# One transformer decoder block: cross attention, its finish and the routing in one block of code, and four expert groups in place of two

## The chip, the cores and the metric

The kernel runs on one core of a Trainium2 chip. The metric is the device time of one execution in microseconds (us), the median of three runs. A core has five engines with instruction streams of their own: TensorE (PE, with PEld for its weight loads), VectorE (DVE), ScalarE (ACT), GpSimd (POOL) and SyncE (SP), which meet in semaphores. A matrix product of float32 operands is two matmul instructions per call here.

## The reference, cut to what matters

```python
x = _layernorm(x + self_attention(x))            # 16 heads of 32, relative positions
x = _layernorm(x + _L0_xattn_ref(x, ctx_768, ...))
x = _layernorm(x + _L0_ffn_ref(x, ...))

def _L0_xattn_ref(x, context, ...):
    attn = jax.nn.softmax(einsum('bhqd,bhkd->bhqk', q, k) * scale, axis=-1)
    return einsum('bhqk,bhkd->bhqd', attn, v) @ Wo + bo

def _L0_ffn_ref(x, Wm, bm, expert_emb, W1, b1, W2, b2, Wo, bo):
    t = (x @ Wm + bm).reshape(bs * L_ * H, HD)   # 8 parts of 64 per token
    w = jax.nn.softmax(t @ expert_emb, axis=-1)
    topw, topi = jax.lax.top_k(w, K)             # 2 of 16 experts
    hmid = gelu(einsum('td,edi->tei', t, W1) + b1)
    eo = einsum('tei,eio->teo', hmid, W2) + b2
    return (eo[topi] * topw).sum(axis=1) @ Wo + bo
```

x is 8 x 512 x 512, the context 8 x 512 x 384, all float32.

## The kernel before

The program is a row of stages, each a block of its own that loads from HBM, computes, stores, and ends with every engine meeting: `project_relative`, `attend_relative`, `finish` (self), `project` (cross), then for each half of the batches (4 batches, 16 tiles of 128 tokens) `attend`, `finish` and `route`, then `run_experts` twice and `finish_mixture`.

`attend` (L855) works in quads: one token tile by one chunk of four heads, 4 quads to a tile, 64 to a stage. For a quad PE makes scores (L952), two heads' transposes (L966), the values product of the quad before (L982), the other two heads' transposes, and after a tile's last quad it spreads the inverse sums (L996). DVE negates the scores into SBUF (L1054), ACT takes the exponentials (L1022) two quads ahead, and ACT and DVE copy the transposes out of the two banks of ps_turned (L1030, L1068).

`finish` (L1112) is the output product (L1202), bias on POOL (L1189), residual sum, layer norm, transposes (L1213) and two stores by ACT: `out` (L1239), issued right behind the root of the batch after it, and `out_t` (L1253), behind the four copies. SP loads the residual of batch b+2 (L1167) when the store of batch b has landed. `route` (L1365) is the FFN input product (L1434), its bias, transposes (L1444), logits (L1456), the choice of two experts (L1534 to L1603, on DVE), ranks and counts (L1492), and the row of each token part in a table sorted by expert (L1632 to L1665). SP writes zeros over that table first (L1411).

Rows of one expert are padded to blocks of 512, so a group of experts' work has at most BLOCKS = (2 * COLUMNS * 128 + 16 * 511) // 512 + 1 blocks, and all of them are computed: 80 for 128 columns. `Dispatch` scatters tokens into the table by 256 indirect DMAs on POOL (L1695), for the first half beside the second `attend`, for the second beside the first `run_experts`. `Gather` (L1721) fetches the results by 256 more: the first half's beside the second `run_experts`, the second half's beside `finish_mixture`. In a block PE transposes (L1816), multiplies (L1828) and multiplies again (L1842), ACT applies gelu (L1875), DVE adds the bias (L1928).

`finish_mixture` goes through 32 tiles: DVE weighs and adds the two rows (L2074, L2082), PE transposes (L2008), ACT copies (L2037), PE multiplies the tile before (L2019), DVE adds the residual (L2089) and normalises (L2103), ACT takes the root (L2042). Only tiles of the second half wait for the gather.

## Time and profile before

| | |
|---|---|
| median of 3 runs | 4191.5 us (4188.91 to 4194.5) |
| the profiled execution | 4191.12 us, its span 4189.4 us |
| PE busy, granted clock (mean) | 3517.7 us, 84% of the span; 0.928 of full speed |
| DVE, ACT, POOL busy | 1904.7, 1558.7, 1080.4 us |
| moved by DMA | 703.94 MB |

The span is what the hardware profiler saw of one execution. Busy time is an average over stages with different limits, so a stage is read by itself. The granted clock is 1.00 at 2.4 GHz and 0.50 at 1.2 GHz; a value between is a mean.

### The profile page before, as it was taken

How to read it: one execution, taken by the hardware profiler on the slowest of the kernel's cores; microseconds unless marked ns; L12 is line 12 of the kernel's file. 1: busy time of each engine (PE TensorE's matmuls, PEld its weight loads, DVE VectorE, ACT ScalarE, POOL GpSimd, SP SyncE). 2: the span in 40 equal slices, each digit the busy share in tenths (PEclk: the TensorE clock that was granted, in tenths of full speed). 3: DMA queues.
4: the chain of work that ended last, by engine and by line, in shares of the span. 5: the costliest groups of instructions: out<-in, count | busy, mean ns of one | idle time of the engine just before them, and what ended most of it. 6: DMA issues, size and time to landing. Idle time of an engine off the chain costs nothing. (4 is left out here: it accounts for less than half of the span.)

```text
span 4189.4 us, 95678 instructions
## 1 busy us (share of the span) xinstructions
PE 3517.7 (84%) x37768; PEld 2191.5 (52%) x37776; DVE 1904.7 (45%) x4056; ACT 1558.7 (37%) x3397; POOL 1080.4 (26%) x1134
## 2 busy tenths in 40 slices
PE   8999979899899978799899774996776998997555
PEld 3333357677777744344566443664344775775222
DVE  0344446655566523000788347884354222222444
ACT  1333346555566501111788113884111222221000
POOL 0000000000000012000000102776205776776776
PEclk9999989999999989899899886998887998998887
DMA  5899976655566435533220453222444443554222
GB/s 181 324 398 387 394 263 250 221 228 200 196 244 224 169 134 176 176 139 123 75 72 17 153 207 122 71 73 74 163 161 129 136 136 109 135 136 118 69 80 61
DMA packets 376210, 703.94 MB, mean 168 GB/s; under 512 B 102928, under 2 KB 203440, under 8 KB 338480
## 3 DMA queue, kind: packets, MB, share of 16 engines
q1 hardware_dynamic: 267056, 560.33, 37.1%
q10 hardware_dynamic: 73856, 96.49, 6.5%
q0 software_dynamic: 34944, 42.01, 3.6%
q8 instruction: 270, 4.42, 0.4%
q14 instruction: 84, 0.69, 0.1%
HBM read 388.29 MB, written 310.38 MB: 167 GB/s over the span
## 5 line engine op out<-in xcount | busy, mean ns | idle before, releaser
L1695 POOL DMA_INDIRECT rows_in<-dispatch_tokens,moe_place x512 | 492.7, 962 | 182.6 <-issue 165.0
L1721 POOL DMA_INDIRECT moe_gathered<-rows_out,moe_place x512 | 491.7, 960 | 165.2 <-issue 165.2
L725 ACT ACTIVATE self_attend_probs<-self_attend_probs,self_attend_low 128x512 f32<-128x512 f32 x512 | 364.2, 714 | 172.6 <-DVE self_attend_low L790 172.6
L1022 ACT ACTIVATE cross_attend_probs<-cross_attend_probs,cross_attend_low 128x512 f32<-128x512 f32 x512 | 364.7, 714 | 123.3 <-DVE cross_attend_probs L1054 123.3
L790 DVE CUSTOM_DVE_ANT_0 self_attend_probs<-self_attend_ps_scores,self_attend_probs 128x512 f32<-128x512 f32 x512 | 329.6, 686 | 94.2 <-DMA self_attend_probs<-relative_scores 63.6
L1054 DVE TENSOR_SCALAR_CACHE_REDUCE cross_attend_probs<-cross_attend_ps_scores 128x512 f32<-128x512 f32 x512 | 331.4, 685 | 90.1 <-PE cross_attend_ps_scores L952 90.1
L1875 ACT ACTIVATE group_experts_middle<-group_experts_ps_middle 128x512 f32<-128x512 f32 x320 | 173.7, 595 | 486.0 <-PE group_experts_ps_middle L1828 483.2
L1842 PEld LDWEIGHTS group_experts_ps_result<-group_experts_second,group_experts_middle 128*128 128x128 f32 x2560 | 310.9, 192 | 75.6 <-issue 75.6
L612 PE MATMUL self_attend_ps_turned<-self_attend_ident,self_attend_probs 128*128 128x128 f32 x2048 | 281.7, 280 | 65.6 <-ACT self_attend_probs_t L732 49.1
L612 PEld LDWEIGHTS self_attend_ps_turned<-self_attend_ident,self_attend_probs 128*128 128x128 f32 x2048 | 220.5, 141 | 174.7 <-ACT self_attend_probs L725 105.6
L429 DVE COPY self_project_staging<-self_project_ps_rel 128x1024 f32<-128x1024 f32 x128 | 156.7, 1224 | 330.6 <-PE self_project_ps_rel L346 310.9
L1828 PE MATMUL group_experts_ps_middle<-group_experts_rows_t,group_experts_first 96*128 96x512 f32 x640 | 305.0, 599 | 0.0
L1842 PE MATMUL group_experts_ps_result<-group_experts_second,group_experts_middle 128*128 128x64 f32 x2560 | 303.1, 272 | 0.0
L966 PEld LDWEIGHTS cross_attend_ps_turned<-cross_attend_ident,cross_attend_probs 128*128 128x128 f32 x2048 | 221.4, 142 | 153.7 <-ACT cross_attend_probs L1022 95.5
L966 PE MATMUL cross_attend_ps_turned<-cross_attend_ident,cross_attend_probs 128*128 128x128 f32 x2048 | 279.8, 280 | 25.8 <-ACT cross_attend_probs_t L1030 23.1
L1928 DVE TENSOR_TENSOR group_experts_result<-group_experts_ps_result,group_experts_bias 128x256 f32<-128x256 f32 x160 | 67.9, 424 | 447.0 <-PE group_experts_ps_result L1842 447.0
L667 PE MATMUL self_attend_ps_turned<-self_attend_probs_t,self_attend_shifted_v 128*64 128x64 f32 x8192 | 256.5, 222 | 10.8 <-issue 10.7
L667 PEld LDWEIGHTS self_attend_ps_turned<-self_attend_probs_t,self_attend_shifted_v 128*64 128x64 f32 x8192 | 248.6, 136 | 28.3 <-issue 26.6
L201 POOL MEMSET self_finish_ident<- 128x128 f32 x1 | 0.2, 204 | 960.5 <-POOLq L47 960.5
L952 PE MATMUL cross_attend_ps_scores<-cross_attend_keys,cross_attend_queries 32*128 32x512 f32 x1024 | 175.3, 663 | 55.9 <-DMA cross_attend_keys<-k_t 54.4
L399 ACT ACTIVATE self_project_staging<-self_project_ps_rel 128x1024 f32<-128x1024 f32 x128 | 131.0, 1024 | 224.4 <-PE self_project_ps_rel L346 212.5
L801 DVE COPY self_attend_probs_t<-self_attend_ps_turned 128x512 f32<-128x512 f32 x256 | 176.2, 688 | 83.7 <-PE self_attend_ps_turned L612 69.9
(179 smaller groups left out, 5128.6 us busy)
## 6 DMA issues: line engine op xcount, KB each, us to landing
relative_scores<-self_project_staging SPq DMA_DIRECT2D x128, 1024.0 KB, 7.8
self_attend_probs<-relative_scores SPq DMA_DIRECT2D x128, 1024.0 KB
self_attend_shifted_v<-in_relative_v SPq DMA_DIRECT2D x16, 2096.0 KB
rows_in<-route_zeros SPq DMA_DIRECT2D x2, 10240.0 KB
group_experts_rows<-rows_in SPq DMA_DIRECT2D x160, 128.0 KB
rows_out<-group_experts_result ACTq DMA_DIRECT2D x160, 128.0 KB
group_experts_first<-in_w SPq DMA_DIRECT2D x160, 64.0 KB
group_experts_second<-in_w SPq DMA_DIRECT2D x160, 64.0 KB
```

Source lines behind the costliest of these rows:

```text
L612: last = nc.tensor.transpose(ps_turned[:, g % 2, t, :], probs[quad % RING][:, g, t * P:(t + 1) * P], ident[:, :])
L667: last = nc.tensor.matmul(turned_sums[2 * D_HEAD * lane:2 * D_HEAD * (lane + 1), n * 64:(n + 1) * 64], shifted_v[:, shift:shift + 2, :], p ...
L725: nc.scalar.activation(probs[quad % RING][:, g, :], probs[quad % RING][:, g, :], ACT.Exp, bias=low[:, quad % SETS, g:g + 1], scale=-1.0, a ...
L790: nc.vector.tensor_tensor_reduce(out=probs[quad % RING][:, g, :], in0=ps_scores[:, g, :], in1=probs[quad % RING][:, g, :], scale=-1.0, sca ...
L801: nc.vector.tensor_copy(probs_t[:, :, HEADS_PER_CHUNK * (quad % QUADS) + g, 0:BLOCK_ROWS], ps_turned[:, g % 2, :, :]).then_inc(turned_copi ...
L966: last = nc.tensor.transpose(ps_turned[:, g % 2, t, :], probs[quad % QUAD_RING][:, g, t * P:(t + 1) * P], ident[:, :])
L1022: nc.scalar.activation(probs[quad % QUAD_RING][:, g, :], probs[quad % QUAD_RING][:, g, :], ACT.Exp, bias=low[:, quad % QUAD_RING, g:g + 1] ...
L1054: nc.vector.tensor_scalar(probs[quad % QUAD_RING][:, g, :], ps_scores[:, g, :], -1.0, BIG, ALU.mult, ALU.min, accum_out=low[:, quad % QUAD ...
L1695: pool.indirect_dma_start(out=self.rows_in, out_offset=bass.IndirectOffsetOnAxis(ap=self.routing.place[n][:, column:column + 1], axis=0), ...
L1721: pool.indirect_dma_start(out=self.rows[:, tile, n, part * SUB:(part + 1) * SUB], out_offset=None, in_=self.rows_out, in_offset=bass.Indir ...
L1828: last = nc.tensor.matmul(ps_middle[:, parts * half + part, :], first[slot][:, part * P:(part + 1) * P], rows_t[half][:, :], start=True, s ...
L1842: last = nc.tensor.matmul(ps_result[:, half, quarter * SUB:(quarter + 1) * SUB], middle[half][:, part, quarter * P:(quarter + 1) * P], sec ...
```

## The change

`attend`, the second use of `finish`, and `route` are replaced by one block, `cross_route` (L1101 of the changed kernel). It goes through 151 steps. Step s does what `attend` did for quad s, and single pieces of later work for earlier tiles: for tile t the spread at step 4t+3, copy and scaling at 4t+4, output product, residual sum, moments and root at 4t+5, normalising and transposes at 4t+6, FFN input product and bias at 4t+7, transposes at 4t+8, logits at 4t+9. For batch b the choice of experts is at 16b+22 to 16b+25, ranks and counts at 16b+26 to 16b+28. A group of 2 batches has its rows placed in eight pieces from step 45+32g. POOL dispatches groups 0 to 2 inside the block, group 3 beside the first `run_experts`. The products all go through one PSUM bank, ps_x; transposes of later work use bank 0 of ps_turned. The attended values, `second_t` and `hidden` no longer go through HBM. The cross bias is added to `first` in the self `finish`, by a second POOL operation per tile, and ACT stores `first` after that. Groups have 2 batches: 64 columns and BLOCKS = 48, four `run_experts` and 192 blocks in all. The last gather has 128 indirect DMAs.

```diff
-def finish(nc, stage, a_t, w, bias, residual, out, out_t):
+def finish(nc, stage, a_t, w, bias, residual, next_bias, out, out_t):
...
+            def add_next_bias(batch):
+
+                for tile in range(tiles):
+                    pool.wait_ge(turned, tiles * (batch + 2) + tile + 1)
+                    nc.gpsimd.tensor_tensor(res[batch % 2][:, tile, :], res[batch % 2][:, tile, :], next_all[:, :],
+                                            ALU.add).then_inc(biased_again, 1)
+
+            for batch in range(2 * turns):
+                add_bias(batch)
+                if batch > 0:
+                    add_next_bias(batch - 1)
+            add_next_bias(2 * turns - 1)
...
-                act.wait_ge(normalised, tiles * (batch + 1))
-                stand(act, alone)
-                act.dma_start(by_partition(out, batch * (SEQ * D_MODEL),
-                                           [[D_MODEL, P], [P * D_MODEL, tiles], [1, D_MODEL]]),
-                              res[half][:, :, :]).then_inc(stored[half], 16)
...
+                act.wait_ge(biased_again, tiles * (batch + 1))
+                stand(act, alone)
+                act.dma_start(by_partition(out, batch * (SEQ * D_MODEL),
+                                           [[D_MODEL, P], [P * D_MODEL, tiles], [1, D_MODEL]]),
+                              res[half][:, :, :]).then_inc(stored[half], 16)
...
-GROUP_BATCHES = BATCH // 2
+GROUP_BATCHES = 2
+GROUPS = BATCH // GROUP_BATCHES
 TOKEN_TILES = GROUP_BATCHES * TOK_TILES
 COLUMNS = TOKEN_TILES * PARTS
+BATCH_COLUMNS = TOK_TILES * PARTS
 ROWS_AT_ONCE = 512
 BLOCKS = (2 * COLUMNS * P + EXPERTS * (ROWS_AT_ONCE - 1)) // ROWS_AT_ONCE + 1
-BF16 = mybir.dt.bfloat16
+MOST_BLOCKS = COLUMNS * P // ROWS_AT_ONCE
+HIDDEN_RING = 2 * TOKEN_TILES
+QUAD_RING = 3
+TURNED_RING = 2
+RES_RING = 3
+PER_TILE = 16 * 2 * PARTS
 
 
 class Routing:
@@ -1318,40 +1088,75 @@
...
+    tiles = BATCH * TOK_TILES
+    quads = tiles * CHUNKS
+    lead = 2
+    steps_in_all = 32 * (GROUPS - 1) + 55
...
+        ps_scores = mem.psum("ps_scores", [P, HEADS_PER_CHUNK, SEQ])
+        ps_turned = mem.psum("ps_turned", [P, 2, TOK_TILES, P])
+        ps_out = mem.psum("ps_out", [P, CHUNKS, P])
+        ps_x = mem.psum("ps_x", [P, D_MODEL])
...
+            for group in range(GROUPS):
+                sp.dma_start(by_partition(rows_in[group], 0, [[repeats * 512, P], [512, repeats], [1, 512]]),
+                             zeros[:, :].unsqueeze(1).to_broadcast([P, repeats, 512])).then_inc(rows_zeroed, 16)
...
+            for group in range(GROUPS - 1):
+                pool.wait_ge(places_ready, group + 1)
+                for at in range(TOKEN_TILES):
+                    tile = TOKEN_TILES * group + at
+                    if tile >= 2:
+                        pool.wait_ge(sent[tile % 2], PER_TILE * (tile // 2))
...
+            def turn_second(tile):
+
+                pe.wait_ge(normalised, tile + 1)
+                pe.wait_ge(turned_copied_act, min(2 * (CHUNKS * tile + 7), 2 * quads))
...
+            for step in range(steps_in_all):
+                if step + lead < quads:
+                    scores(step + lead)
+                if tile_at(step, 9) is not None:
+                    logits_of(tile_at(step, 9))
+                if step < quads:
+                    transpose(step, 0)
+                    transpose(step, 1)
+                if 0 < step <= quads:
+                    values_product(step - 1)
+                if tile_at(step, 5) is not None:
+                    output_product(tile_at(step, 5))
+                if tile_at(step, 7) is not None:
+                    hidden_of(tile_at(step, 7))
+                if step < quads:
+                    transpose(step, 2)
+                    transpose(step, 3)
+                if tile_at(step, 3) is not None:
+                    spread_inverse(tile_at(step, 3))
+                if tile_at(step, 6) is not None:
+                    turn_second(tile_at(step, 6))
+                if tile_at(step, 8) is not None:
+                    turn_hidden(tile_at(step, 8))
+                if batch_at(step, 26) is not None:
+                    rank_of(batch_at(step, 26))
+                if batch_at(step, 28) is not None:
+                    counts_of(batch_at(step, 28))
...
+            def deviate(tile):
+                act.wait_ge(moments_ready, tile + 1)
+                nc.scalar.activation(deviation[tile % 2][:, :], moments[tile % 2][:, 1:2], ACT.Sqrt,
+                                     bias=eps[:, :]).then_inc(deviation_ready, 1)
...
+            for step in range(steps_in_all):
+                issued = step + lead
+                if tile_at(step, 4) is not None:
+                    copy_spread(tile_at(step, 4))
+                if tile_at(step, 7) is not None:
+                    copy_second(tile_at(step, 7))
+                if tile_at(step, 9) is not None:
+                    copy_hidden(tile_at(step, 9))
+                if batch_at(step, 27) is not None:
+                    copy_rank(batch_at(step, 27))
+                if issued < quads:
+                    exponential(issued, 0)
+                if step < quads:
+                    copy_turned(step, 0)
+                if issued < quads:
+                    exponential(issued, 1)
+                if step < quads:
+                    copy_turned(step, 2)
+                if issued < quads:
+                    exponential(issued, 2)
+                    exponential(issued, 3)
+                if batch_at(step, 23) is not None:
+                    shifted_exponential(batch_at(step, 23))
+                if batch_at(step, 25) is not None:
+                    gap_exponential(batch_at(step, 25))
+                if tile_at(step, 5) is not None:
+                    deviate(tile_at(step, 5))
...
+            for step in range(steps_in_all):
+                issued = step + lead
+                if tile_at(step, 3) is not None:
+                    invert(tile_at(step, 3))
+                if issued < quads:
+                    negate_scores(issued, 0)
+                    negate_scores(issued, 1)
+                if tile_at(step, 9) is not None:
+                    copy_logits(tile_at(step, 9))
+                if step < quads:
+                    copy_turned(step, 1)
+                if tile_at(step, 6) is not None:
+                    normalise(tile_at(step, 6))
+                if issued < quads:
+                    negate_scores(issued, 2)
+                    negate_scores(issued, 3)
+                if tile_at(step, 5) is not None:
+                    add_residual(tile_at(step, 5))
+                if tile_at(step, 7) is not None:
+                    add_hidden_bias(tile_at(step, 7))
+                if step < quads:
+                    copy_turned(step, 3)
+                if tile_at(step, 4) is not None:
+                    scale_out(tile_at(step, 4))
+                if tile_at(step, 5) is not None:
+                    moments_of(tile_at(step, 5))
+                if batch_at(step, 28) is not None:
+                    copy_counts(batch_at(step, 28))
+                for part in range(4):
+                    if batch_at(step, 22 + part) is not None:
+                        choose(batch_at(step, 22 + part), part)
+                if step >= 45 and (step - 45) % 32 < 8 and (step - 45) // 32 < GROUPS:
+                    places_of((step - 45) // 32, (step - 45) % 32)
...
+        with ExitStack() as tokens:
+            token_mem = Memory(nc, tokens, "tokens")
+            hid = [token_mem.sbuf(f"hid{n}", [P, D_MODEL]) for n in range(HIDDEN_RING)]
+            cross_route(nc, q_t, k_t, v, w["cross_wo"], first, second, w["ffn_wm"], w["ffn_bm"], w["expert_emb"], hid,
+                        routing, rows_in)
+            experts(0, Dispatch(Memory(nc, tokens, "dispatch"), hid, routing[GROUPS - 1], rows_in[GROUPS - 1]))
+        gathered = [mem.sbuf(f"gathered{n}", [P, TOKEN_TILES, 2, D_MODEL]) for n in range(GROUPS)]
+        for n in range(GROUPS - 1):
+            with ExitStack() as moves:
+                experts(n + 1, Gather(nc, Memory(nc, moves, f"gather{n}"), rows_out[n], routing[n], gathered[n]))
```

**ACT around the root.** In the steady part of `attend` before (cross_attend_probs are the exponentials, cross_attend_probs_t the copied transposes):

```order
L1022 ACTIVATE cross_attend_probs,cross_attend_total<-cross_attend_probs,cross_attend_low 128x512
L1030 ACTIVATE cross_attend_probs_t<-cross_attend_ps_turned 128x512
L1022 ACTIVATE cross_attend_probs,cross_attend_total<-cross_attend_probs,cross_attend_low 128x512 x3
L1030 ACTIVATE cross_attend_probs_t<-cross_attend_ps_turned 128x512
L1022 ACTIVATE cross_attend_probs,cross_attend_total<-cross_attend_probs,cross_attend_low 128x512
L1030 ACTIVATE cross_attend_probs_t<-cross_attend_ps_turned 128x512
```

The same queue now, from the copies of the step that has a tile's moments on:

```order
L1506 ACTIVATE cross_probs_t<-cross_ps_turned 128x512
L1498 ACTIVATE cross_probs,cross_total<-cross_probs,cross_low 128x512
L1506 ACTIVATE cross_probs_t<-cross_ps_turned 128x512
L1498 ACTIVATE cross_probs,cross_total<-cross_probs,cross_low 128x512 x2
L1518 ACT_TABLE_LOAD
L1518 ACTIVATE cross_deviation<-cross_moments,cross_eps 128x1
L1498 ACT_TABLE_LOAD
L1498 ACTIVATE cross_probs,cross_total<-cross_probs,cross_low 128x512
L1506 ACTIVATE cross_probs_t<-cross_ps_turned 128x512
L1498 ACTIVATE cross_probs,cross_total<-cross_probs,cross_low 128x512
L1506 ACTIVATE cross_probs_t<-cross_ps_turned 128x512
```

Two table loads and the root have come between the last exponentials of a step and the first of the next, and so ahead of the next copy of transposes (L1506).

**PE over two of four steps.** Before, a quad was four rows:

```order
L952 MATMUL cross_attend_ps_scores<-cross_attend_keys,cross_attend_queries 128x512 x4
L966 MATMUL cross_attend_ps_turned<-cross_attend_ident,cross_attend_probs 128x128 x8
L982 MATMUL cross_attend_ps_out<-cross_attend_probs_t,cross_attend_values 32x128 x16
L966 MATMUL cross_attend_ps_turned<-cross_attend_ident,cross_attend_probs 128x128 x8
L952 MATMUL cross_attend_ps_scores<-cross_attend_keys,cross_attend_queries 128x512 x4
L966 MATMUL cross_attend_ps_turned<-cross_attend_ident,cross_attend_probs 128x128 x8
L982 MATMUL cross_attend_ps_out<-cross_attend_probs_t,cross_attend_values 32x128 x16
L966 MATMUL cross_attend_ps_turned<-cross_attend_ident,cross_attend_probs 128x128 x8
```

Now, from the scores of a step 4t+9 (which is also 4(t+1)+5) to the end of the next:

```order
L1329 MATMUL cross_ps_scores<-cross_keys,cross_queries 128x512 x4
L1436 MATMUL cross_ps_x<-cross_emb,cross_hid_t 128x32 x4
L1346 MATMUL cross_ps_turned<-cross_ident,cross_probs 128x128 x8
L1362 MATMUL cross_ps_out<-cross_probs_t,cross_values 32x128 x16
L1390 MATMUL cross_ps_x<-cross_wo,cross_out 128x512 x4
L1346 MATMUL cross_ps_turned<-cross_ident,cross_probs 128x128 x8
L1329 MATMUL cross_ps_scores<-cross_keys,cross_queries 128x512 x4
L1346 MATMUL cross_ps_turned<-cross_ident,cross_probs 128x128 x8
L1362 MATMUL cross_ps_out<-cross_probs_t,cross_values 32x128 x16
L1346 MATMUL cross_ps_turned<-cross_ident,cross_probs 128x128 x8
L1399 MATMUL cross_ps_turned<-cross_ident,cross_res 128x128 x4
```

Logits of one tile and the output product of the next stand in the first of these steps, the transposes of the normalised tile (L1399) at the end of the second.

**ACT in the self `finish`.** Before, in its loop:

```order
L1232 ACTIVATE self_finish_deviation<-self_finish_moments,self_finish_eps 128x4
L1239 ISA
L1239 DMA first<-self_finish_res 128x4x512
L1246 ISA
L1247 ACTIVATE self_finish_turned_out<-self_finish_ps_turned 128x4x128
L1246 REGISTER_ALU
L1247 ACTIVATE self_finish_turned_out<-self_finish_ps_turned 128x4x128
L1246 REGISTER_ALU
L1247 ACTIVATE self_finish_turned_out<-self_finish_ps_turned 128x4x128
L1246 REGISTER_ALU
L1247 ACTIVATE self_finish_turned_out<-self_finish_ps_turned 128x4x128
L1253 DMA first_t<-self_finish_turned_out 128x4x512
```

Now:

```order
L996 ACTIVATE self_finish_deviation<-self_finish_moments,self_finish_eps 128x4
L1004 ISA
L1005 ACTIVATE self_finish_turned_out<-self_finish_ps_turned 128x4x128
L1004 REGISTER_ALU
L1005 ACTIVATE self_finish_turned_out<-self_finish_ps_turned 128x4x128
L1004 REGISTER_ALU
L1005 ACTIVATE self_finish_turned_out<-self_finish_ps_turned 128x4x128
L1004 REGISTER_ALU
L1005 ACTIVATE self_finish_turned_out<-self_finish_ps_turned 128x4x128
L1011 ISA
L1011 DMA first_t<-self_finish_turned_out 128x4x512
L1015 DMA first<-self_finish_res 128x4x512
```

The store of `first` has moved from behind the root to behind the four copies and the store of first_t.

## Rows read from the trace of the kernel before

**Rows 1.** Windows, by stage: window, us, busy (count) by engine, PEclk, DMA share, GB/s
```profile
1499.90:1685.50 185.60, 139.92 (x384) 70.13 (x384) 66.95 (x137) 21.69 (x41) 40.00 (x34) 0.87 0.53 188
1992.20:2317.40 325.20, 299.73 (x4096) 203.94 (x4096) 264.14 (x688) 257.44 (x641) 0.46 (x2) 0.97 0.16 54
2417.00:2568.30 151.30, 86.39 (x324) 50.98 (x328) 85.81 (x116) 17.42 (x30) 2.94 (x8) 0.74 0.35 134
2568.30:2915.90 347.60, 299.59 (x4096) 203.70 (x4096) 263.99 (x688) 256.20 (x640) 248.06 (x258) 0.94 0.25 86
3166.40:3505.70 339.30, 314.32 (x1920) 235.44 (x1920) 86.62 (x166) 88.11 (x161) 245.63 (x259) 0.96 0.47 138
3505.70:3837.10 331.40, 314.81 (x1920) 235.76 (x1920) 86.34 (x166) 86.85 (x160) 242.01 (x258) 0.97 0.48 129
3837.10:4189.40 352.30, 185.00 (x384) 87.20 (x384) 148.00 (x289) 26.55 (x65) 250.64 (x258) 0.79 0.26 75
```

**Rows 2.** The chain that ended last, by engine
```profile
POOL 6%; issue 2%; PE 0%; DVE 0%; DMA 0%; POOLq 0%
```

**Rows 3.** Timeline of DVE in finish_mixture: start, duration, instruction, idle before and releaser
```profile
3964.39 0.69 DVE L2089 TENSOR_TENSOR mixture_res<-mixture_ps,mixture_res 128x512 f32<-128x512 f32 x1 [5.68 <-PE mixture_ps L2019]
...
3974.68 0.69 DVE L2089 TENSOR_TENSOR mixture_res<-mixture_ps,mixture_res 128x512 f32<-128x512 f32 x1 [5.62 <-PE mixture_ps L2019]
...
4171.08 1.29 DVE L2074 TENSOR_TENSOR moe_gathered<-moe_gathered,moe_weight 128x512 f32<-128x512 f32 x2 [3.72 <-DMA moe_gathered<-rows_out,moe_place]
```

**Rows 4.** Timeline of attend, steady: DVE's scaling of two tiles, and PE
```profile
2223.97 0.68 DVE L1080 TENSOR_TENSOR cross_attend_out<-cross_attend_ps_out,cross_attend_out 128x512 f32<-128x512 f32 x1
...
2243.06 0.68 DVE L1080 TENSOR_TENSOR cross_attend_out<-cross_attend_ps_out,cross_attend_out 128x512 f32<-128x512 f32 x1
...
2217.47 1.08 PE L996 MATMUL cross_attend_ps_spread<-cross_attend_ident,cross_attend_inverse 128*32 128x128 f32 x32
...
2227.73 1.14 PE L952 MATMUL cross_attend_ps_scores<-cross_attend_keys,cross_attend_queries 32*128 32x512 f32 x8
...
2229.82 1.08 PE L982 MATMUL cross_attend_ps_out<-cross_attend_probs_t,cross_attend_values 128*32 128x128 f32 x32
2231.15 1.06 PE L966 MATMUL cross_attend_ps_turned<-cross_attend_ident,cross_attend_probs 128*128 128x128 f32 x8 [0.24 <-ACT cross_attend_probs_t L1030]
```

**Rows 5.** Timeline of route: PE's logits and input product
```profile
2460.11 0.98 PE L1456 MATMUL route_ps_logits<-route_emb,route_hid_t 128*128 128x32 f32 x8
...
2463.16 13.98 PE L1434 MATMUL route_ps<-route_weights,route_src 128*128 128x512 f32 x32
```

**Rows 6.** Timeline of ACT: a copy and an exponential in attend; root and table load in finish_mixture
```profile
2217.20 0.60 ACT L1030 ACTIVATE cross_attend_probs_t<-cross_attend_ps_turned 128x512 f32<-128x512 f32 x1 [0.16 <-PE cross_attend_ps_turned L966]
...
2217.69 0.71 ACT L1022 ACTIVATE cross_attend_probs<-cross_attend_probs,cross_attend_low 128x512 f32<-128x512 f32 x1
...
3863.14 1.28 ACT L2042 ACT_TABLE_LOAD   x1
3864.44 0.29 ACT L2042 ACTIVATE mixture_deviation<-mixture_moments,mixture_eps 128x1 f32<-128x1 f32 x1
```

**Rows 7.** Timeline of the self finish, one batch
```profile
1564.48 0.38 ACTq L1239 DMA_DIRECT2D first<-self_finish_res  x1
...
1566.03 1.94 PE L1213 MATMUL self_finish_ps_turned<-self_finish_ident,self_finish_res 128*128 128x128 f32 x8 [3.67 <-ACT self_finish_turned_out L1247]
...
1577.03 4.94 POOL L1189 TENSOR_TENSOR self_finish_res<-self_finish_res,self_finish_bias_all 128x512 f32<-128x512 f32 x4 [16.18 <-DMA self_finish_res<-in_x]
```

**Rows 8.** Timeline of DVE in route: first and last operation of placing the rows
```profile
2538.84 4.42 DVE L1632 TENSOR_TENSOR_SCAN route_until<-route_carry,route_counts 128x2048 f32<-128x2048 f32 x1
...
2567.04 0.20 DVE L1665 CAST moe_block_expert<-route_expert_float 128x80 int32<-128x80 f32 x1
```

**Rows 9.** The page's group of dispatching DMAs
```profile
L1695 POOL DMA_INDIRECT rows_in<-dispatch_tokens,moe_place x512 | 492.7, 962 | 182.6 <-issue 165.0
```

**Rows 10.** The experts' bias sums in the second run_experts: duration min/median/max, first and last start
```profile
L1928 DVE TENSOR_TENSOR group_experts_result<-group_experts_ps_result,group_experts_bias x80: 423/424/425, 3525.1 to 3830.2; 128x256 f32<-128x256 f32 x80
```

1008 lines of the change are left out of this document (489 added, 519 removed).

## The prediction

> **What bounds the kernel now.** I first cut the span into its stages by windows [rows 1]. The cross part, from the first `attend` to the end of the second `route`, is 3166.4 - 1992.2 = 1174.2 us: 325.2 for attend, then about 100 for finish and 151 for route, 348 for the second attend, 99 and 151 again. In both attend windows PE is busy for about 299.7 us (in the first, 92% of 325.2); in route it is busy for 86.4 of 151.3 and DVE for 85.8, at a granted clock of 0.74, so neither is full: that is what the change wants to merge. The second attend is 22 us longer because POOL's dispatch (248 us busy) ends it. In the two expert stages PE is busy for 95%. In the mixture no engine is full by this view.
>
> The chain that ended last gives POOL only 6% [rows 2]. It runs through the last gather, and suggests that gathers bound the mixture. The timeline there says otherwise [rows 3]: DVE waits for PE 5.6 us in each tile, and a tile takes 3974.68 - 3964.39 = 10.3 us; only the last wait, 3.72 us, ends with a gather.
>
> **cross_route: PE's work per tile.** A quad is scores 1.14, two sets of transposes 1.06 each, values product 1.08 [rows 4]: 4.4 us with the gaps between, 17.7 for four. With the spread (1.08) that makes 18.8; the steady tile takes 2243.06 - 2223.97 = 19.1 [rows 4], which shows PE as the bound. Added per tile: FFN product 13.98/4 = 3.5, the output product of the same shape 3.5, logits 0.98 [rows 5], two sets of four transposes (half of a 1.06 each, about 1.15 with their start), and 0.15 for ranks and counts. Sum 28.1 us.
>
> **The same block: what the added work makes wait.** ACT does the root of a tile's moments in step 4t+5, and each root needs a table load ahead and the exponentials one behind. From the rows of [rows 6]: when the output product ends, at T, PE makes the step's second transposes, and ACT's copy of them ends near T+1.4; two exponentials of 0.71 follow (T+2.9), a load of 1.28, the root 0.29 (T+4.5), a load (T+5.8), the next step's exponential (T+6.5) and its first copy 0.60 (T+7.2 with the gaps). The next step's second transposes need this copy, as ps_turned has two banks; PE would reach them at T + 1.06 + 1.14 + 1.06 + 1.08 = T+4.4. So PE stands 2.8 us in every tile. I add three waits of 0.3 to 0.45 per tile, of the size of the 0.24 that PE waits for a copy now [rows 4], where PE meets the copied attended values, the copied transposes and the copied hidden values: 1.3 in all. A tile then takes 28.1 + 2.8 + 1.3 = 32.2 us.
>
> DVE has about 24 us of work in a tile of 32, so on average it is under the bound, but not in bursts. The choice of experts is (85.81 - 11 - 2.8 - 28.4)/4 = 10.9 us per batch [rows 1], where 11 is 16 bias sums of 0.68, 2.8 the copies, and 28.4 the placing of a half's rows, from its scan to its last operation [rows 8]; half of that, about 15, falls to a group now. Each delays DVE's share of the copies. I charge 3.2 us per batch and 3 per group: about 35 in all, an estimate.
>
> Sum: head and drain of attend are 325.2 - 16 x 19.1 = 20, and the first output product comes near 45 us. The last one is at 45 + 31 x 32.2 - 10 (steps without scores at the end) + 35 = 1068. The last tail (normalising to logits 13, choice 11, ranks 3, placing 15) gives 1110. POOL has its own end: places of group 2 are ready at step 114, which by the same sum is 45 + 27.25 x 32.2 + 28 for the bursts up to there = about 951 us, and its 128 dispatch DMAs cost (492.7 + 165.0)/512 = 1.285 us each [rows 9], 165, and 5 for the landing: 1121. **POOL ends the block, at 1121 us; against 1174.2 this is -53.** The earlier groups' dispatch lies beside PE and costs nothing while a group's 165 us stay under its 8 x 32 = 258. If the cover were gone, the cost would be 165 a group. Zeroing grows from 21 to 25 MB and stands at the start, but its rows are wanted first by a dispatch near 380 us, and the next batch's loads at about 120: nothing, at most 15 us if they are late.
>
> **Experts.** The second stage does 80 blocks, first to last bias sum 3830.2 - 3525.1 = 305.1 over 79 gaps = 3.86 us [rows 10], and 331.4 - 305.1 = 26.3 around them [rows 1]. 48 blocks make 47 x 3.86 + 26.3 = 207.7 us. Four stages 831 against 339.3 + 331.4 = 670.7: **+160.** Dispatch or gather beside each is at most 165 us, so it stays under cover. This term is padding and framing: 30 more gaps (116 us) and two more heads and drains (53), less the 8 us by which the first stage is longer now.
>
> **Self finish.** There is a loop: the store of a batch, behind the next batch's root, at 1564.48, releases the residual load, and its landing releases the bias at 1577.03, DVE and the next root [rows 7]. The store now follows the last transposes (1566.03 + 1.94 = 1567.97) and POOL's second bias of the last tile (4.94/4 = 1.24): 1569.2, so 4.7 later. Six loads are gated so, 28 us, and the end comes 5 later: **+33** (18 if half is covered, 45 if the store also meets the first_t store). The second biases of the other tiles are free: POOL waits 16 us per batch for a DMA [rows 7].
>
> **Mixture.** 128 of 256 gathers are gone. The tiles wait for PE and not for them, so only the last wait goes: **-4.** What is late next is the same chain as before.
>
> Total: 4189.4 - 53 + 160 + 33 - 4 = 4325.4 for the span, call it 4326. The profiled execution took 4191.12, 1.7 over its span, and the median of the runs is 4191.5, so I add 2: **4328 us**, 3.3% slower.
>
> **Where a rule bears on it.** The row shows a table load of 1.28 us with the root 0.02 behind its end and no other time [rows 6]; the sum charges two such loads, 2.6 us, per root. The Trainium skill ("ScalarE: Activation LUTs", section "What ACT_TABLE_LOAD costs") states 1283 ns for the load and a drain of about 1380 ns beside it, 2.66 us for each switch. By that the stall would be 2.8 us longer in each tile, 27 tiles, about 75 us more. The trace agrees on the load and shows no drain.
>
> **Rivals.** A, the forecast, has a chance of 0.61.
>
> B: PE's stall is absorbed, because the exponentials run two quads ahead and the copy after the root can use slack elsewhere. For it: ACT is busy for only 264 of 325 us in attend. Against it: queue order puts the copy behind the root in every tile. A tile takes 29.6, and the 27.25 tiles ahead of group 2's places 71 less: near 4257. Chance 0.15.
>
> C: the clock. Stages in which PE stands about 5 us per tile have a granted clock of 0.79 and 0.74; steady attend has 0.97 [rows 1]. With 2.8 us stalls the next matmuls could run at half clock; if one or two 3.5 us products per tile take 5.4 each, as an estimate from the mean clocks of these stages, that is 1.9 to 3.8 us on each of the same 27 tiles, 51 to 103: about 4380 to 4430. Chance 0.13.
>
> D, a table switch that drains ACT: price by the nearest row, a second 1.28 at each load, 2 x 1.28 x 27 = 69: near 4397. The row of the root speaks against it. Chance 0.05.
>
> E, the other side: the mixture is bound by the gather after all, as the chain says. Then 128 fewer issues of 1.285 take 165 us off it instead of 4, and the kernel ends at 4328 - 161 = 4167, faster. It decides once DVE's tile period without a wait for a gather is under some 5 us instead of 10.3; [rows 3] show that it isn't. Chance 0.02.
>
> F: more stalls than I count, so that a tile takes 36 us and the block is no shorter than before. 27.25 x 3.8 = 104 more: about 4432. Chance 0.04; above the range.
>
> **How the numbers follow.** The range goes from 4250, just under B, to 4420, which takes in the self finish (18 to 45), D and most of C; outside lie E, F and the ends of A, under 0.2. Less than 0.2% (8 us, about what a measurement of this kernel can tell from no change) needs the experts' 160 us to be matched by gains that no row shows: same 0.02, faster 0.03 (E and a rest), slower 0.95.
>
> **What would show it.** Right: an output product every 32 us, and 64 table loads in the block; PE idle for 2.8 us, released by ACT's copy, in the step behind each root; POOL's last dispatch at the block's end; self finish 218 us with its residual loads 4.7 later; four expert stages of 208; the mixture about 348. Wrong: a mixture far under 348 (E), a mean clock in the block under 0.9 (C), gaps around the loads (D), a tile period of 30 (B) or 36 (F).

## The result and the profile after

The changed kernel takes 4305.1 us (median of 4 runs, 4302.1 to 4314.0) against 4190.8 for the kernel before beside it: a ratio of 1.0275, 95% interval 1.0257 to 1.0293. The forecast was 4328 us, in a range of 4250 to 4420. The profiled execution's span is 4305.3 us, 115.9 more than before.

Windows of the changed kernel by stage: self finish, cross_route, the first and the last run_experts, mixture. Columns as in [rows 1].

```profile
1499.80:1711.50 211.70, 141.69 (x384) 71.61 (x384) 67.94 (x137) 21.00 (x41) 81.13 (x66) 0.82 0.47 166
2018.70:3148.30 1129.60, 922.10 (x9217) 579.98 (x9232) 753.42 (x1794) 661.30 (x1495) 382.02 (x392) 0.91 0.21 74
3148.30:3351.60 203.30, 189.61 (x1152) 141.57 (x1152) 52.91 (x102) 53.38 (x97) 124.55 (x131) 0.96 0.43 122
3760.20:3963.50 203.30, 189.32 (x1152) 141.56 (x1152) 52.93 (x102) 52.12 (x96) 122.65 (x130) 0.96 0.46 122
3963.50:4305.30 341.80, 178.92 (x384) 85.42 (x384) 147.59 (x289) 26.53 (x65) 128.05 (x130) 0.80 0.22 66
```

| stage | before | after | difference | forecast |
|---|---|---|---|---|
| self finish | 185.6 | 211.7 | +26.1 | +33 |
| cross part | 1174.2 | 1129.6 | -44.6 | -53 |
| expert stages | 670.7 | 3963.5 - 3148.3 = 815.2 | +144.5 | +160 |
| mixture | 352.3 | 341.8 | -10.5 | -4 |

The four differences sum to 115.5 of 115.9. The chain that ended last, by engine, was POOL's in [rows 2] and is now

```profile
PE 4%; DVE 3%; issue 0%; DMA 0%; SPq 0%
```

since no gather ends a wait at the end any more, though the mixture was hardly shorter. A plain tile of the block, PE and then ACT on the timeline of the changed kernel, from the step with the output product to the next:

```profile
2529.36 1.08 PE L1362 MATMUL cross_ps_out<-cross_probs_t,cross_values 128*32 128x128 f32 x32
2533.36 1.06 PE L1346 MATMUL cross_ps_turned<-cross_ident,cross_probs 128*128 128x128 f32 x8 [2.91 <-ACT cross_probs_t L1506]
2534.82 0.96 PE L1399 MATMUL cross_ps_turned<-cross_ident,cross_res 128*128 128x128 f32 x4 [0.40 <-ACT cross_probs_t L1506]
2535.71 2.09 PE L1329 MATMUL cross_ps_scores<-cross_keys,cross_queries 32*128 32x512 f32 x8
...
2529.01 1.28 ACT L1518 ACT_TABLE_LOAD   x1
2530.31 0.29 ACT L1518 ACTIVATE cross_deviation<-cross_moments,cross_eps 128x1 f32<-128x1 f32 x1
2530.62 1.28 ACT L1498 ACT_TABLE_LOAD   x1
2531.92 0.72 ACT L1498 ACTIVATE cross_probs<-cross_probs,cross_low 128x512 f32<-128x512 f32 x1
2532.64 0.58 ACT L1506 ACTIVATE cross_probs_t<-cross_ps_turned 128x512 f32<-128x512 f32 x1
```

This is the forecast stall: load, root, load, exponential, copy, one directly behind the other, and PE standing 2.91 us (forecast 2.8) until the copy has ended. The scores behind it take 2.09 us against 1.14 in [rows 4]; the granted clock from 2535.70 to 2537.70 us is 0.50, which is 1.2 GHz, and the stall costs about one more microsecond in many tiles. The view of waits for PE in the block says how much of it there is:

```profile
PE cross_ps_turned L1346 <- ACT cross_probs_t L1506: 113.7, 65, 4.2
...
PE cross_ps_turned L1422 <- ACT cross_probs_t L1506: 12.3, 30, 0.7
...
PE cross_ps_turned L1399 <- ACT cross_probs_t L1506: 5.4, 14, 0.4
```

The columns are us in total, times, the longest. But some waits are 4.15 and 3.31 us, not 2.91. They belong to tiles in which DVE has a piece of placing the rows, and that became the question for the experiments. The ACT and PE rows of one such tile show already that behind the second load the exponential waits for DVE, by as much as PE's wait is longer:

```profile
2396.82 1.28 ACT L1498 ACT_TABLE_LOAD   x1
2399.35 0.72 ACT L1498 ACTIVATE cross_probs<-cross_probs,cross_low 128x512 f32<-128x512 f32 x1 [1.25 <-DVE cross_probs L1597]
...
2400.79 1.07 PE L1346 MATMUL cross_ps_turned<-cross_ident,cross_probs 128*128 128x128 f32 x8 [4.15 <-ACT cross_probs_t L1506]
```

In the self finish, ACT's two stores and POOL's second bias of one batch:

```profile
1568.52 0.30 ACT L996 ACTIVATE self_finish_deviation<-self_finish_moments,self_finish_eps 128x4 f32<-128x4 f32 x1 [21.66 <-DVE self_finish_moments L1052]
...
1572.26 0.39 ACTq L1011 DMA_DIRECT2D first_t<-self_finish_turned_out  x1
1573.50 0.38 ACTq L1015 DMA_DIRECT2D first<-self_finish_res  x1
...
1570.61 2.72 POOL L947 TENSOR_TENSOR self_finish_res<-self_finish_res,self_finish_next_all 128x512 f32<-128x512 f32 x2 [3.08 <-PE self_finish_ps_turned L977]
```

The store of first leaves 4.98 us behind the root; in [rows 7] it left before the transposes. The next root is at 1593.47, a period of 24.95 us, where the same loop took about 21.1 before.

### The profile page after: what moved, and what is told of

Same layout as the page of the kernel before. It is cut to its first block and busy times, and to the rows that moved or that the text cites. A ratio compares the mean times of both kernels' runs of the same rounds, so it can differ in the third digit from the quotient of the medians.

```text
span 4305.3 us, 98315 instructions
## 1 busy us (share of the span) xinstructions
PE 3655.5 (85%) x38529; PEld 2286.2 (53%) x38544; DVE 1931.2 (45%) x4180; ACT 1682.5 (39%) x3573; POOL 1090.8 (25%) x1122
## 5 line engine op out<-in xcount | busy, mean ns | idle before, releaser
L1096 POOL DMA_INDIRECT rows_in<-tokens_hid,moe_place x512 | 504.3, 985 | 782.5 <-DVEq L1748 620.4
L1956 PEld LDWEIGHTS group_experts_ps_result<-group_experts_second,group_experts_middle 128*128 128x128 f32 x3072 | 373.0, 192 | 90.3 <-issue 90.3
L1498 ACT ACTIVATE cross_probs<-cross_probs,cross_low 128x512 f32<-128x512 f32 x512 | 364.5, 714 | 138.0 <-DVE cross_probs L1597 137.7
L1346 PE MATMUL cross_ps_turned<-cross_ident,cross_probs 128*128 128x128 f32 x2048 | 294.6, 290 | 115.0 <-ACT cross_probs_t L1506 113.7
L1346 PEld LDWEIGHTS cross_ps_turned<-cross_ident,cross_probs 128*128 128x128 f32 x2048 | 243.8, 150 | 249.4 <-ACT cross_probs L1498 172.3
L1597 DVE TENSOR_SCALAR_CACHE_REDUCE cross_probs<-cross_ps_scores 128x512 f32<-128x512 f32 x512 | 331.3, 685 | 87.4 <-PE cross_ps_scores L1329 85.6
L1942 PE MATMUL group_experts_ps_middle<-group_experts_rows_t,group_experts_first 96*128 96x512 f32 x768 | 369.3, 604 | 0.0
L1956 PE MATMUL group_experts_ps_result<-group_experts_second,group_experts_middle 128*128 128x64 f32 x3072 | 363.6, 272 | 0.0
L667 PEld LDWEIGHTS self_attend_ps_turned<-self_attend_probs_t,self_attend_shifted_v 128*64 128x64 f32 x8192 | 247.5, 136 | 28.8 <-issue 26.9
L1506 ACT ACTIVATE cross_probs_t<-cross_ps_turned 128x512 f32<-128x512 f32 x256 | 150.6, 588 | 246.9 <-PE cross_ps_turned L1346 245.7
L732 ACT ACTIVATE self_attend_probs_t<-self_attend_ps_turned 128x512 f32<-128x512 f32 x256 | 150.8, 589 | 168.0 <-PE self_attend_ps_turned L612 158.4
```

What stands on the lines that cost most here:

```text
L667: last = nc.tensor.matmul(turned_sums[2 * D_HEAD * lane:2 * D_HEAD * (lane + 1), n * 64:(n + 1) * 64], shifted_v[:, shift:shift + 2, :], p ...
L1096: pool.indirect_dma_start(out=rows_in, out_offset=bass.IndirectOffsetOnAxis(ap=routing.place[n][:, column:column + 1], axis=0), in_=tokens ...
L1346: last = nc.tensor.transpose(ps_turned[:, g % 2, t, :], probs[quad % QUAD_RING][:, g, t * P:(t + 1) * P], ident[:, :])
L1498: nc.scalar.activation(probs[quad % QUAD_RING][:, g, :], probs[quad % QUAD_RING][:, g, :], ACT.Exp, bias=low[:, quad % 4, g:g + 1], scale= ...
L1597: nc.vector.tensor_scalar(probs[quad % QUAD_RING][:, g, :], ps_scores[:, g, :], -1.0, BIG, ALU.mult, ALU.min, accum_out=low[:, quad % 4, g ...
L1942: last = nc.tensor.matmul(ps_middle[:, parts * half + part, :], first[slot][:, part * P:(part + 1) * P], rows_t[half][:, :], start=True, s ...
```

## The experiments

Three questions were open. For the block: PE's stall is ACT's table loads alone (the forecast), or it has a second cause. For the expert stages: padding or the stages' own ends. For the mixture: its own chain, or the gather. Each run is one execution unless a number of runs or an interval stands beside it. The changed kernel's four executions spread over 12 us, so a difference of that size in one execution's time shows nothing by itself; the waits and the lengths of stages in the traces carry these readings.

**root_exp, root_twice.** The same queue without table switches (an exponential stands in place of the root, which is left out), and with four loads a tile in place of two.

```diff
 # root_exp
-moments[tile % 2][:, 1:2], ACT.Sqrt,
+moments[tile % 2][:, 1:2], ACT.Exp,
 # root_twice, behind the root
+nc.scalar.activation(spare[:, 0:1], eps[:, :], ACT.Exp)
+nc.scalar.activation(spare[:, 1:2], eps[:, :], ACT.Sqrt)
```

> Against the changed kernel; the root of each tile's moments is replaced by an exponential of them, so the output is not the reference's and ACT has the same instructions but no table loads in the block. Theory (the two loads of 1.28 us hold ACT's next copy and so PE): PE's wait before the second transposes of step 4t+6 falls from 3.0 to about 0.4 us, the matmuls behind it run at the full clock, the tile period falls from 32.9 to about 29 us, and the kernel by 31 x 3.7 = 110 to 125 us, to about 4185. Rival (ACT's work other than the loads, or DVE's, is the bound): a new wait of 2 us or more appears elsewhere in the tile, the period stays above 31 us, and the kernel loses under 60 us.

> Against the changed kernel; behind each root an exponential and a root of one constant are added, so that each tile has four table loads in place of two and 0.5 us more of ACT's small work. Theory: all of it lies on PE's path, 2 x 1.28 + 0.5 = 3.1 us a tile plus a longer stretch at the lower clock, so the tile period goes from 32.9 to 36 to 37 us and the kernel to 4305 + 31 x 3.1 to 4.0 = 4400 to 4430. Rival (part of a switch is hidden by ACT's slack): under 2 us a tile, below 4365. Rival (a switch drains ACT beyond the load): the rows show more than 1.3 us from the start of a load to the next operation, and over 4.5 us a tile.

root_twice: 4409.3 us, in the expected 4400 to 4430; the block takes 1233.7, 104 us more. In ACT's queue and then PE's:

```profile
2589.01 1.28 ACT L1522 ACT_TABLE_LOAD   x1
2590.31 0.20 ACT L1522 ACTIVATE cross_spare<-cross_eps 128x1 f32<-128x1 f32 x1
2590.52 1.28 ACT L1499 ACT_TABLE_LOAD   x1
...
2593.25 1.94 PE L1347 MATMUL cross_ps_turned<-cross_ident,cross_probs 128*128 128x128 f32 x8 [5.92 <-ACT cross_probs_t L1507]
```

PE waits 5.92 us, 3.01 more than 2.91. Each added load costs its 1.28 us on PE's path, and as much as that again is not seen. The tiles that waited 4.15 and 3.31 us wait 5.92 too: the longer loads now hide DVE's pieces entirely.

root_exp: 4255.5 us, 50 less. The theory had expected 110 to 125; by the time the rival held (under 60 us, because work other than the loads is a bound too). The block takes 1077.8. On its timeline, PE in a plain tile, and PE and DVE in a tile with a piece of placing:

```profile
2504.94 1.06 PE L1346 MATMUL cross_ps_turned<-cross_ident,cross_probs 128*128 128x128 f32 x8 [0.60 <-ACT cross_probs_t L1506]
2506.41 0.63 PE L1399 MATMUL cross_ps_turned<-cross_ident,cross_res 128*128 128x128 f32 x4 [0.40 <-ACT cross_probs_t L1506]
2506.97 1.14 PE L1329 MATMUL cross_ps_scores<-cross_keys,cross_queries 32*128 32x512 f32 x8
...
2628.86 1.06 PE L1346 MATMUL cross_ps_turned<-cross_ident,cross_probs 128*128 128x128 f32 x8 [4.15 <-ACT cross_probs_t L1506]
...
2620.84 0.69 DVE L1623 TENSOR_TENSOR cross_res<-cross_ps_x,cross_res 128x512 f32<-128x512 f32 x1 [2.74 <-PE cross_ps_x L1390]
...
2623.13 2.26 DVE L1721 TENSOR_TENSOR_SCAN cross_until<-cross_carry,cross_counts 128x1024 f32<-128x1024 f32 x1
2625.43 1.23 DVE L1723 TENSOR_TENSOR cross_counts<-cross_until,cross_counts 128x1024 f32<-128x1024 f32 x1
2626.68 0.69 DVE L1597 TENSOR_SCALAR_CACHE_REDUCE cross_probs<-cross_ps_scores 128x512 f32<-128x512 f32 x1
```

A plain tile is as the theory says: 0.60 us of waiting, full clock behind it, and 28.8 us from one output product to the next. But with a piece PE still waits 4.15 us, with no table load anywhere. DVE stands 2.74 us for the output product, then sums, takes moments, does its piece (3.5 us), and only then scales the next scores; ACT's exponential and the copy behind it wait for them. So two paths end in the same wait, and the loads hid the second. Thirteen tiles, those in which DVE has a piece of choosing or placing in the step of the root, still wait 2.96 us or more in root_exp, and in none of them is the wait more than 0.1 us shorter than in the changed kernel.

**early, exp_early.** DVE's piece goes ahead of the wait for the output product, in the changed kernel and in root_exp. (gap_exponential moves to the head of ACT's step.)

```diff
+if step % CHUNKS == 1:
+    route_pieces(step)
 if tile_at(step, 5) is not None:
     add_residual(tile_at(step, 5))
...
+if step % CHUNKS != 1:
+    route_pieces(step)
```

> Against the changed kernel; in a step of the form 4t+5 DVE does its piece of choosing or placing ahead of the residual sum, in the time in which it waited 2.1 to 2.7 us for the output product, and ACT takes the exponentials of the gap one step's work earlier. Table loads stay. Theory (two paths lead to PE's wait, ACT's table loads and DVE's pieces, and the longer one counts, so that they hide each other): only what DVE's pieces cost above the loads goes, 4.15 to 2.9 and 3.3 to 2.9 in two tiles of each group and 0.1 in others, about 8 us with the clock behind them, so 4292 to 4302. Rival (their costs add): the pieces in three to four steps of eight go too, and the kernel gains 40 us or more.

> Against root_exp, the kernel whose root is replaced by an exponential (the output is not the reference's), with the same move of DVE's pieces as in early. Theory (without loads PE's wait of 0.6 us in plain tiles, and of 3.0 to 4.2 in tiles with a piece, is DVE's path): all tiles wait 0.6 to 1.0 us, every tile takes 28.8 to 30.2 us, the mean period falls from 30.95 to 29.3, and the kernel by 31 x 1.6 = 50 us, from 4255 to about 4205. Rival (the pieces cost their time wherever they stand, as DVE is short of it): the waits come back in another step, and under 20 us are won.

exp_early: 4206.4 us, as expected (4205). Its block takes 1033.4, and no wait in a step with a root is above 1.1. Tiles take 28.8 to 29.4 us, but for every fourth one (30.2 to 33.1), in which DVE does three pieces of choosing experts, pieces that no edit moved ahead of a wait, and PE waits about 1.5 us for ACT's copy in the step behind the second of them. early: 4291.5 us (expected 4292 to 4302), the block 1112.2; every wait in a step with a root is 2.92 now. The tile that waited 4.15 us, in early and then in exp_early:

```profile
2397.54 1.06 PE L1346 MATMUL cross_ps_turned<-cross_ident,cross_probs 128*128 128x128 f32 x8 [2.92 <-ACT cross_probs_t L1506]
...
2365.43 1.07 PE L1346 MATMUL cross_ps_turned<-cross_ident,cross_probs 128*128 128x128 f32 x8 [1.08 <-ACT cross_probs_t L1506]
```

By the blocks' lengths the move is worth 17 us beside the loads and 44 without them; the loads' removal is worth 52 us beside the late pieces and 79 beside the early ones. So the two costs hide each other. The windows of the two blocks, early and exp_early, show what the time is made of:

```profile
2017.10:3129.30 1112.20, 908.36 (x9217) 571.13 (x9232) 751.93 (x1794) 661.45 (x1495) 384.38 (x392) 0.93 0.21 75
2017.30:3050.70 1033.40, 882.05 (x9217) 556.08 (x9232) 749.07 (x1794) 581.38 (x1433) 383.88 (x392) 0.95 0.23 81
```

For the same 9217 recorded matmuls PE is busy for 922.1 us in the changed kernel, 908.4 in early and 882.1 in exp_early, at a granted clock of 0.91, 0.93 and 0.95. So of the 96 us between the changed kernel and exp_early, 56 are PE standing less, and 40 are the same matmuls done faster; of early's 17 us, 14 are of the second kind. No run tried the clock by itself.

**root_moved.** The root in ACT's gap of the next step. DVE's normalising is moved behind two more scalings too, which the lines below leave out.

```diff
+if tile_at(step, 6) is not None:
+    deviate(tile_at(step, 6))
 if step < quads:
     copy_turned(step, 2)
...
-if tile_at(step, 5) is not None:
-    deviate(tile_at(step, 5))
```

> Against the changed kernel; ACT takes the root in the next step, between the second exponential and the second copy, where it waited about 2.2 us for transposes, and DVE normalises two scalings later. The number of table loads is the same. Theory (it is the place in ACT's queue that costs, since ACT has slack there): the wait of 3.0 us falls to 1.0 or less, 1.5 to 2.5 us a tile are won, 4305 - 31 x 2 = about 4240. Rival (wherever the loads stand, ACT is short by 2.6 us in a tile): PE's wait moves to the next transposes at the same size, the period stays within 0.5 us of 32.9, and the time within 15 us of 4305.

4339.3 us: slower by 34, which neither theory had; the block takes 1160.6, 31 more. In plain tiles the wait of 2.91 did fall to 0.60. The view of PE's waits shows what took its place:

```profile
PE cross_ps_turned L1346 <- ACT cross_probs_t L1506: 73.3, 65, 4.2
PE cross_ps_turned L1399 <- DVE cross_res L1636: 56.8, 32, 2.9
...
PE cross_ps_turned L1346 <- ACT cross_probs L1498: 14.6, 12, 1.3
```

The normalised tile is later, and PE waits 1.94 us for it in most tiles; in some it then waits up to 1.3 us for exponentials. ACT had a gap there, but PE's next need stood right behind it. DVE reaches the normalising early and waits there for the root, so it is the root's place that makes the tile late, and not DVE's new order:

```profile
2549.62 0.17 DVE L1634 RECIPROCAL cross_factor<-cross_deviation 128x1 f32<-128x1 f32 x1 [1.25 <-ACT cross_deviation L1518]
```

**self_once, self_ring3.** The self finish without the cross bias and with the old place of the store; and with both biases and three residual buffers.

```diff
 # self_once
-act.wait_ge(biased_again, tiles * (batch + 1))
+act.wait_ge(normalised, tiles * (batch + 1))
 # self_ring3
-res = [... for n in range(2)]
+res = [... for n in range(3)]
+if batch >= 3:
+    sp.wait_ge(stored[batch % 3], 16 * (batch // 3))
```

> Against the changed kernel; the self finish leaves the cross bias out (so the output lacks it) and stores first right behind the next batch's root again, as the kernel before did. Theory (the later store alone makes the loop longer): the self finish goes from 211.7 back to 185.6 us and the kernel to 4305 - 26 = 4279. Rival (POOL's second bias also slows the first through contention, or the order of SP's loads changed): 190 to 205 us are left.

> Against the changed kernel; the self finish has three residual buffers in place of two, so that the load of a batch waits for the store three batches back; its loops are written out. Both biases stay. Theory (the period of 25 us per batch is the loop over two buffers from store to load to bias to root): the period falls to PE's and DVE's own work, 15 to 17 us, the stage from 211.7 to 150 to 165 us, and the kernel to about 4250. Rival (DMA, which moves 4 MB per batch, or the wait of the source load, is next in line): 18 us or more per batch, the stage at 175 or above.

self_once: the stage takes 183.8 us (185.6 before the change); the kernel 4282.5, as expected (4279). self_ring3: 165.7, the kernel 4262.7, 42 less. Its root comes each 17.6 or 19.3 us. The loop over two buffers was the whole cost of the second bias, and 20 us of the old time too. The stage lies just above the expected 150 to 165, at the rate that the rival put at 18; what holds it there was not tried.

**before96.** The kernel before with 192 blocks in two stages.

```diff
-BLOCKS = (2 * COLUMNS * P + EXPERTS * (ROWS_AT_ONCE - 1)) // ROWS_AT_ONCE + 1
+BLOCKS = 96
```

> Against the kernel before, with nothing changed but the number of blocks per expert stage, 96 in place of 80: 192 in all, as in the changed kernel, but in two stages. Theory (padding is most of the 144 us that the expert stages cost more): 32 blocks at 3.84 us are 123, less 2 x 6.8 since the stage is then ended by its own blocks and no longer by the gather or dispatch of 329 us, so two stages of about 388, 776 in all, the kernel 105 to 110 us slower than before, about 4298; the other 35 to 40 us of the changed kernel's stages are the heads and drains of two more stages. Rival (a stage costs little and the blocks of the changed kernel are themselves dearer): 125 us or more.

4310.1 us, 121 above the median of 4189.1 of the kernel before (13 runs); expected were 105 to 110, and 125 or more by the rival. Its two expert stages in windows:

```profile
3170.70:3565.80 395.10, 376.20 (x2304) 282.12 (x2304) 103.55 (x198) 105.49 (x193) 245.63 (x259) 0.97 0.47 136
3565.80:3955.30 389.50, 376.25 (x2304) 282.16 (x2304) 103.11 (x198) 104.20 (x192) 242.12 (x258) 0.98 0.47 127
```

784.6 - 670.7 = 113.9 us are the price of 32 blocks; 815.2 - 784.6 = 30.6 of two more stages. So padding is four fifths of the term. The rest of the 121 us lies outside these stages, in one execution.

**mix_before, mix_after.** One edit on PE, in the kernel before and in the changed one.

```diff
 for tile in range(all_tiles + 1):
+    if tile > 0:
+        multiply(tile - 1)
     if tile < all_tiles:
         transpose(tile)
-    if tile > 0:
-        multiply(tile - 1)
```

> Against the kernel before; in the mixture PE multiplies the tile before ahead of the transposes of the next tile, in place of behind them. Theory (the mixture before was bound by the chain DVE, transposes, product, DVE at 10.3 us a tile, with the gather hidden just below it): with the chain cut the period falls below 7 us, and the gather of 256 indirect DMAs, 329 us, becomes the bound; the mixture goes from 352 to 335 to 345 us and the kernel by 7 to 17 us. Rival (the chain is not that one, or the clock eats it): no change within 4 us.

> Against the changed kernel, with the same edit of the mixture's order on PE. Theory: the gather of 128 needs only 165 us, so the same edit is now worth 100 to 135 us: the mixture from 341.8 to 205 to 240 us, the kernel to 4170 to 4205, below the time before. That would show that the 164 us fewer of gathers are a gain that the chain of 10.3 us a tile hid. Rival (something else holds the mixture near 10 us a tile, as DVE, the stores of ACT or the clock): under 40 us.

mix_before: 4186.0 us (10 runs), a ratio to before of 0.9992 (0.9982 to 1.0002), no change; the mixture 351.7. mix_after: 4155.3 us (4 runs), 0.9927 (0.9908 to 0.9946) of the kernel before; the mixture 192.7, 149 less. DVE's timeline in mix_before (two tiles near the end), then in mix_after:

```profile
4104.57 1.31 DVE L2074 TENSOR_TENSOR moe_gathered<-moe_gathered,moe_weight 128x512 f32<-128x512 f32 x2 [15.04 <-DMA moe_gathered<-rows_out,moe_place]
...
4124.73 1.29 DVE L2074 TENSOR_TENSOR moe_gathered<-moe_gathered,moe_weight 128x512 f32<-128x512 f32 x2 [14.83 <-DMA moe_gathered<-rows_out,moe_place]
```

```profile
4040.13 0.69 DVE L2203 TENSOR_TENSOR mixture_res<-mixture_ps,mixture_res 128x512 f32<-128x512 f32 x1
...
4045.16 0.69 DVE L2203 TENSOR_TENSOR mixture_res<-mixture_ps,mixture_res 128x512 f32<-128x512 f32 x1 [0.30 <-PE mixture_ps L2133]
```

With the chain cut a tile takes 5.0 us in mix_after, half of the 10.3 in [rows 3]. In mix_before a tile of the second half takes 20.2 us, the time of its 16 gathers. In the kernel before, the gather of 256 was hidden just below the chain and took its place at the same height; my expectation of 335 to 345 left out the stage's head and tail around its 329 us. With 128 it doesn't. So with this order on PE the smaller groups shorten the mixture by 351.7 - 192.7 = 159 us, where without it they brought 10.5. The expert stages pay 144.5 for them, so on the two terms together they are then worth about 15.

**best2.** The changed kernel with the three edits that pay (early, self_ring3, mix_after), and the inverse root on DVE, so that the block has no table load of its own:

```diff
+then(nc.vector.tensor_scalar(factor[:, :], variance, -0.5 * START ** 3,
+                             1.5 * START - 0.5 * START ** 3 * LN_EPS, ALU.mult, ALU.add))
+for n in range(3):
+    then(nc.vector.scalar_tensor_tensor(square[:, :], factor[:, :], variance, factor[:, :], ALU.mult, ALU.mult))
+    then(nc.vector.tensor_scalar(square[:, :], square[:, :], -0.5, 1.5, ALU.mult, ALU.add))
+    then(nc.vector.tensor_tensor(factor[:, :], factor[:, :], square[:, :], ALU.mult))
```

> The changed kernel with four edits: the inverse root by three Newton steps on DVE (ten operations of one column, no table loads in the block), DVE's pieces early, three residual buffers in the self finish, and the product ahead of the transposes in the mixture. Theory: 44 us from the self finish, 145 to 155 from the mixture, and 31 x 2.5 to 3.4 = 75 to 105 from the block, if the ten small operations (about 2 us a tile) lie in DVE's slack: 4305 less 265 to 305, so 4000 to 4040, below both kernels. Rival (the Newton steps hold DVE's next scores as the pieces did): the block gains under 50 us, and the kernel is at 4060 or above.

4062.0 us (5 runs, 4054.2 to 4070.9), 0.9698 of the kernel before (0.9679 to 0.9718): 3% faster than it and 5.6% faster than the changed one. The self finish (167.4) and the mixture (192.3) brought what was expected. But the block takes 1084.3, 28 less than early and 51 more than exp_early, so here the rival held (under 50 us from the block, 4060 or above). A plain tile's rows:

```profile
2034.73 0.66 PE L1402 MATMUL cross_ps_turned<-cross_ident,cross_res 128*128 128x128 f32 x4 [1.28 <-DVE cross_res L1643]
2035.32 1.75 PE L1332 MATMUL cross_ps_scores<-cross_keys,cross_queries 32*128 32x512 f32 x8
```

PE waits 1.28 us in each tile for the normalised tile behind the ten small operations, where it waited 0.40 for a copy in exp_early, and its scores take 1.75 us in place of 1.14; a tile takes 31.1 us in the mean, against 29.4. The ten operations are on the path, not in DVE's slack. START is 0.9, and the steps converge only for variances below 3 / 0.81 = 3.7.

## Why the prediction held, and where its steps were off

- **What bounds each stage** was read rightly for the four terms: the stall's place and size (2.91 for 2.8), the mixture's chain (E fell: the mixture with 128 fewer gathers was 10.5 us shorter, and mix_after shows what they could have given), POOL as the end of the block (group 2's first dispatch 954 us into the block for 951, the block 1129.6 for 1121).
- **The block's tile** was 28.1 + 2.8 + 1.3 = 32.2. The plain tile of root_exp takes 28.8 with waits of 0.60, 0.40, 0.25 and 0.40, so PE's own work is 27.2, not 28.1. With 2.91 for 0.60 that gives 31.1, and the ten plain tiles of the changed kernel (DVE has no piece in them) take 31.1 to 33.9, in the mean 32.3: 1.2 us are the clock behind the stall, which A had left out. It is C's mechanism, below C's price of 1.9 to 3.8; the block's mean clock is 0.91, just above the 0.9 that was to speak for C. That 32.2 came so near is in part luck: 0.9 too much for PE's work stood against 1.2 for the clock.
- **The bursts** of DVE's pieces were 35 us, added to the stall as if the two were independent. Measured, the first 30 tiles take 992.1 us, 22 more than 30 plain ones at 32.3; in root_exp they take 938.1, 73 more than 30 at 28.8. So the term was mis-sized, and exp_early and early show that it was wrong in kind too: beside the loads the late place of the pieces cost 17 us, without them 44. Of the 15 us that early leaves, about 9 are the wait of 1.5 us in place of 0.25 in each of the seven tiles in which DVE does three pieces of choosing (an estimate from these waits). In the mean the forecast had 33.3 us from one output product to the next; measured are 32.74.
- **A against D.** The added loads in root_twice cost 3.01 us for two loads and two small operations: 1.28 for each, with no drain. The Trainium skill ("ScalarE: Activation LUTs", section "What ACT_TABLE_LOAD costs") gives 2.66 us a switch; by that root_twice should have waited 2.8 us longer still. The rows show the load and nothing beside it: the next load starts 0.01 us behind the small operation ahead of it (2590.31 + 0.20, 2590.52).
- **B** fell: no part of the stall was absorbed in a plain tile. The 264 us that it gives ACT in [rows 1] are DVE's; ACT was busy for 257.4. PE's 95% in both expert stages is 93% in the first. No term rests on either.
- **Experts**, +160 for +144.5: the 26.3 us around the blocks was too high, for the last of the 256 gathers (issued at 3830.46) ended that stage, 6.9 us behind its last bias sum, where the changed kernel's first stage ends 3.8 behind it and before96's last one 3.7. In the changed kernel it is 203.8 - 47 x 3.84 = 23.3, and a block takes (3347.8 - 3167.5)/47 = 3.84 in place of 3.86.
- **Self finish**, +33 for +26.1: the store left 4.98 us behind the root in place of 0.21, so 4.77 later (forecast 4.7). But the loop grew by only 3.85, from about 21.1 to 24.95: the residual load then took 5.56 us from its issue to the bias, where it had taken 1577.03 - 1570.01 = 7.02, and it was issued 0.5 later behind the store. The term had taken this time as fixed. Before, the store of first_t went out 1.2 us ahead of the load, now 7.3; that the transfers met less of each other is likely and was not tried.
- **Mixture**, -4 for -10.5: besides the last wait, PE was busy for 6 us less (185.0 to 178.9) at a clock of 0.80 in place of 0.79. The cause of that was not looked for.
- **The sum** is 23 us above the measured 4305.1: the experts were priced 15.5 us too dear, the self finish 6.9 and the mixture 6.5, and the cross part 8.4 too cheap, so a part of the errors cancelled.

## What to carry to other kernels

Where two engines' queues end in the same wait, take the longer path, not the sum, and look at what PE's clock does behind the wait; and a removed cost is worth only the distance to the next path, which an experiment with the first one gone shows at once. Before a transfer is halved, ask which chain it is hidden under: here one swapped pair of PE's operations decided whether the smaller groups brought the mixture 10 us or 159. Price a stage's fixed part from a stage that its own work ends, not another engine.

## What was not expected of the hardware

After PE had stood for 2.9 us, some of the next groups of matmuls ran wholly or partly at half of the clock, in the tile shown the second and the third (0.96 us for 0.63, 2.09 for 1.14), while in the tile at 2270.09 us, behind the same wait, none did (1.06, 0.63, 1.14). Behind waits of 0.60 us in root_exp and exp_early none did. But in exp_early, behind a wait of 1.59 us at 2200.32, the scores, logits, transposes and a part of the values product ran at half (2.09 us for 1.14, 1.92 for 1.08, 1.95 for 1.07, 1.52 for 1.08), and behind the same kind of wait of 1.5 us in other tiles none did.

A table load took 1.28 us and nothing more wherever the operation behind it waited for nothing else: that operation starts 0.01 to 0.02 us behind it (2529.01 and 2530.31 in the changed kernel), and the load as close behind the operation ahead of it (2530.31 + 0.29 and 2530.62).
